# Experts stage of a language-model tower: two-part rounded operands for the centering and the variance

**Trace summary.** The page is one execution under the profiler, slowest core; times in us unless marked ns, Lnnn a source line. Parts: engine busy times, 40 slices in busy tenths (PEclk is TensorE's granted clock), DMA queues, the critical chain, the costliest instruction groups (busy, mean ns, idle before and its releaser), DMA issues. The chain is left out here.

```text
span 1687.5 us, 28702 instructions
## 1 busy us (share of the span) xinstructions
PE 1423.5 (84%) x9388; PEld 763.8 (45%) x9388; DVE 978.3 (58%) x2922; ACT 837.4 (50%) x1372; POOL 319.5 (19%) x322
## 2 busy tenths in 40 slices
PE   2554445979997979996889986999989989999999
PEld 1211113943335934442455554566556643434343
DVE  4231111168885178885677764899735546666665
ACT  1232222147763157775788883666533324444443
POOL 7777770000000000001100002233155400000000
PEclk8755656989998989997799997999989979999999
DMA  3888875200000200002000000111100000000000
GB/s 72 49 75 53 56 52 33 88 24 1 1 1 24 85 1 1 2 1 78 1 2 2 2 2 10 46 48 47 50 1 0 0 1 19 20 25 19 25 19 32
DMA packets 61342, 45.16 MB, mean 27 GB/s; under 512 B 10042, under 2 KB 54211, under 8 KB 61112
## 3 DMA queue, kind: packets, MB, share of 16 engines
q1 hardware_dynamic: 54840, 37.25, 12.8%
q0 software_dynamic: 6400, 6.57, 5.2%
HBM read 21.96 MB, written 6.81 MB: 17 GB/s over the span
## 5 line engine op out<-in xcount | busy, mean ns | idle before, releaser
L493 POOL DMA_INDIRECT e_rows<-in_item_emb_dram,e_ids x200 | 189.0, 945 | 63.3 <-issue 60.3
L812 ACT ACTIVATE f_g<-f_pf,gelu_b 128x400 f32<-128x400 f32 x256 | 139.1, 601 | 18.2 <-PE f_pf L756 16.1
L674 PE MATMUL c_po<-region,toep 100*100 (+3 forms) x1024 | 121.9, 281 | 18.4 <-PEq L449 7.9
L1625 ACT ACTIVATE x_hm<-x_pf,x_b 128x512 f32<-128x512 f32 x100 | 68.7, 687 | 120.2 <-PE x_pf L1551 119.5
L674 PEld LDWEIGHTS c_po<-region,toep 100*100 100x100 f32 (+1 forms) x1024 | 118.5, 177 | 21.8 <-issue 21.6
L541 PE MATMUL e_pz<-ident,e_rows 128*128 128x128 f32 x100 | 26.4, 415 | 115.7 <-DMA e_rows<-in_item_emb_dram,e_ids 115.7
L1679 DVE TENSOR_SCALAR x_hm<-x_pf,x_b 128x512 f32<-128x512 f32 x100 | 75.1, 751 | 75.2 <-PE x_pf L1551 70.2
L756 PE MATMUL f_pf<-f_z,d1c 64*64 64x400 f32 x1024 | 118.5, 536 | 0.0
L858 DVE BATCH_NORM_STATS2 f_stats<-conv_out 100x6 f32<-100x64 f32 x512 | 108.6, 220 | 0.0
L970 POOL TENSOR_TENSOR a_wbase<-a_wbase,ident 128x128 f32<-128x128 f32 x2 | 1.5, 764 | 544.5 <-DMA a_wbase<-in_r_base_dram 544.5
L1551 PE MATMUL x_pf<-x_xn,x_w1c 64*128 64x512 f32 x400 | 101.2, 625 | 0.0
(11 more groups left out here) (252 smaller groups left out, 3158.2 us busy)
## 6 DMA issues: line engine op xcount, KB each, us to landing
toep<-lag_kernels SPq DMA_DIRECT2D x32, 314.1 KB
region<-e_x SPq DMA_DIRECT2D x100, 64.0 KB, 7.8
out_dram<-x_outs SPq DMA_DIRECT2D x25, 256.0 KB, 2.0
r_wa<-expert_w SPq DMA_DIRECT2D x64, 64.5 KB, 1.8
r_wb<-expert_w SPq DMA_DIRECT2D x64, 64.5 KB, 1.8
e_rows<-in_item_emb_dram,e_ids POOLq DMA_INDIRECT x200
expert_w<-in_r_w_dram SPq DMA_DIRECT2D x1, 2193.0 KB, 7.8
e_dft<-in_dft_dram SPq DMA_DIRECT2D x1, 315.6 KB
```

What stands on the lines that cost most here:

```text
L493: pool.indirect_dma_start(rows[:, t % SLOTS, q * HID:(q + 1) * HID], None, D["item_emb"], bass.IndirectOffsetOnAxis(ap=ids[:, token:token ...
L674: mm = pe.matmul(po[k][bank][0:NJ, (2 * po_par + ch) * NB:(2 * po_par + ch + 1) * NB], toep[0:rows, k, 2 * bank + ch, a:a + SEQ - 1:2], G. ...
L812: act.activation(g[:, n % 2, 2 * ck + par, :], pf[2 * ck + par][:, 0:COLS], ACT.Gelu, bias=G.gelu_b[:, layer, ck:ck + 1]).then_inc(gelu_do ...
L1625: act.activation(hm[:, 0, ck, :], pf[0][ck % 2][:, :], ACT.Relu, bias=b1[:, ck:ck + 1]).then_inc(relu0, 1)
```

**Old kernel.**

| what | value |
|---|---|
| time, median of 3 runs | 1691.32 us (1690.0 to 1693.63) |
| the profiled execution, its own time | 1689.31 us |
| its span in the profile | 1687.5 us |
| TensorE (PE) busy | 1423.5 us, 84% |
| VectorE (DVE) busy | 978.3 us, 58% |
| ScalarE (ACT) busy | 837.4 us, 50% |
| GpSimd (POOL) busy | 319.5 us, 19% |
| experts, 1420 to 1660 us: PE busy | 240.00 of 240 us, granted clock 1.00 |
| the same 240 us: DVE, ACT, POOL busy | 151.20, 111.47, 0.00 us |
| experts, 1360 to 1380 us: PE busy | 13.61 of 20 us, granted clock 0.62 |
| x_norm<-by_position,center_m (L1578) x50 | 28.9 us, mean 661 ns |
| x_norm<-x_square,mean_m (L1599) x50 | 30.0 us, mean 684 ns |

**Computes.**

```
def _layernorm(x, axis=-1, eps=1e-05):
    m = jnp.mean(x, axis=axis, keepdims=True)
    v = jnp.var(x, axis=axis, keepdims=True)
    return (x - m) / jnp.sqrt(v + eps)
...
    def _L1_ffn_ref(x, router_w, router_b, W1, b1, W2, b2):
        ...
        logits = xf @ router_w.T + router_b
        idx = jnp.argmax(logits, axis=-1)
        w1t = jnp.take(W1, idx, axis=0)
        h = jnp.einsum('nd,ndh->nh', xf, w1t) + jnp.take(b1, idx, axis=0)
        h = jax.nn.relu(h)
        w2t = jnp.take(W2, idx, axis=0)
        out = jnp.einsum('nh,nhd->nd', h, w2t) + jnp.take(b2, idx, axis=0)
        out = jax.nn.relu(out)
        return out.reshape(x.shape)
...
    h = h + _L1_ffn_ref(_layernorm(h, axis=-1), ...)
    return h
```

**Modification.** The input of each of the two products is written as a rounded part and the remainder, both of type `F32R`, and each product becomes two accumulating ones with a rounded matrix. GpSimd makes both parts of the stream and the remainder of the squares; ScalarE squares the centered tile twice, once to float32 and once to `F32R`. The parts have one buffer each. The class and functions added near the top (`SquareParts`, `act_square_high`, `square_low`, `pe_variance_parts`) are not called.

```diff
+                    dve.tensor_copy(G.mean_r[:], G.mean_m[:])
...
+        square_parts, stream_parts = sb("square_parts", [128, 2, PCOLS], F32R), sb("stream_parts", [128, 2, PCOLS], F32R)
...
+            @block.gpsimd
+            def _(pool):
+                def step(t, k):
+                    n, q = t, t - 1
+                    if exists(n, NT):
+                        tile = stream[:, ds(n * S4, S4), :]
+                        pair = lambda a: a.rearrange("p (j b) -> p j b", b=NB)
+                        at_least(pool, centered_ready, n)
+                        pool.sem_inc(split_begun, 1)
+                        pool.tensor_copy(pair(stream_parts[:, 0, :]), tile).then_inc(stream_high, 1)
+                        pool.wait_ge(stream_high, n + 1)
+                        pool.sem_inc(split_begun, 1)
+                        pool.tensor_tensor(pair(stream_parts[:, 1, :]), tile, pair(stream_parts[:, 0, :]),
+                                           ALU.subtract).then_inc(stream_low, 1)
+                    if exists(q, NT):
+                        pool.wait_ge(square_ready, q + 1)
+                        pool.wait_ge(square_high, q + 1)
+                        at_least(pool, variance_ready, q)
+                        pool.tensor_tensor(square_parts[:, 1, :], square[:, :], square_parts[:, 0, :],
+                                           ALU.subtract).then_inc(square_low, 1)
+                run_steps(pool, NT, 1, step)
+
             @block.tensor
...
                         at_least(pe, log_ready, n)
-                        pe.matmul(norm[:, :], G.center_m[:], stream[:, ds(n * S4, S4), :], start=True,
+                        pe.wait_ge(stream_low, n + 1)
+                        pe.matmul(norm[:, :], G.center_r[:], stream_parts[:, 0, :], start=True, stop=False)
+                        pe.matmul(norm[:, :], G.center_r[:], stream_parts[:, 1, :], start=False,
                                   stop=True).then_inc(centered_ready, 1)
...
                     if exists(n, NT):
-                        pe.wait_ge(square_ready, n + 1)
-                        pe.matmul(norm[:, :], G.mean_m[:], square[:, :], start=True, stop=True).then_inc(variance_ready, 1)
+                        pe.wait_ge(square_high, n + 1)
+                        pe.wait_ge(square_low, n + 1)
+                        pe.matmul(norm[:, :], G.mean_r[:], square_parts[:, 0, :], start=True, stop=False)
+                        pe.matmul(norm[:, :], G.mean_r[:], square_parts[:, 1, :], start=False,
+                                  stop=True).then_inc(variance_ready, 1)
...
                         act.wait_ge(centered_ready, n + 1)
+                        at_least(act, variance_ready, n)
                         act.activation(square[:, :], norm[:, :], ACT.Square).then_inc(square_ready, 1)
+                        act.activation(square_parts[:, 0, :], norm[:, :], ACT.Square).then_inc(square_high, 1)
```

More of the change, by code:

```diff
@@ L230, in act_quad_rstd, with __init__, act_square_high, square_low @@
     act.activation(L.rstd[:, :, :], L.logvar[:, :, :], ACT.Exp, scale=-0.5).then_inc(L.rstd_ready, 1)
+class SquareParts:
+    def __init__(self, ctx, nc, sem, tag, cols):
+        self.parts = ctx.enter_context(nc.sbuf_tensor(f"{tag}_square_parts", [128, 2, cols], F32R))
+        self.high_ready, self.low_ready = sem("q_high_ready"), sem("q_low_ready")
+def act_square_high(act, Q, L, n, bank=0):
+    act.wait_ge(L.centered_ready, n + 1)
+    at_least(act, L.variance_ready, n)
+    act.activation(L.square[:, :], L.centered_banks[bank][:, 0:L.cols], ACT.Square).then_inc(L.square_ready, 1)
+    act.activation(Q.parts[:, 0, :], L.centered_banks[bank][:, 0:L.cols], ACT.Square).then_inc(Q.high_ready, 1)
+def square_low(eng, Q, L, n):
+    eng.wait_ge(L.square_ready, n + 1)
+    eng.wait_ge(Q.high_ready, n + 1)
+    at_least(eng, L.variance_ready, n)
+    eng.tensor_tensor(Q.parts[:, 1, :], L.square[:, :], Q.parts[:, 0, :], ALU.subtract).then_inc(Q.low_ready, 1)
+def pe_variance_parts(pe, G, Q, L, n):
+    pe.wait_ge(Q.high_ready, n + 1)
+    pe.wait_ge(Q.low_ready, n + 1)
+    at_least(pe, L.log_ready, n)
+    pe.matmul(L.variance[:, 0:L.cols], G.mean_r[:], Q.parts[:, 0, :], start=True, stop=False)
+    pe.matmul(L.variance[:, 0:L.cols], G.mean_r[:], Q.parts[:, 1, :], start=False, stop=True).then_inc(L.variance_ready, 1)
 class StreamParts:
@@ L1490, in phase_experts @@
         square, logvar, rstd = (sb(n, [128, PCOLS]) for n in ("square", "logvar", "rstd"))
+        square_parts, stream_parts = sb("square_parts", [128, 2, PCOLS], F32R), sb("stream_parts", [128, 2, PCOLS], F32R)
+        split_begun, stream_high, stream_low = sem("split_begun"), sem("stream_high"), sem("stream_low")
+        square_high, square_low = sem("square_high"), sem("square_low")
         centered_ready, square_ready, variance_ready = sem("centered_ready"), sem("square_ready"), sem("variance_ready")
@@ L1736, in build @@
         G.ident, G.center_m, G.mean_m = sb("ident", [128, 128]), sb("center_m", [128, 128]), sb("mean_m", [128, 128])
-        G.center_r = sb("center_r", [128, 128], F32R)
+        G.center_r, G.mean_r = sb("center_r", [128, 128], F32R), sb("mean_r", [128, 128], F32R)
         G.flip = sb("flip", [NJ, NJ])
```

**Effect.** The edit saved 0.82% of the run time.

The changed kernel takes 1678.15 us (median of 4 runs, 1676.31 to 1679.31), the kernel before 1691.84 us beside it. The ratio is 0.9918, 95% interval 0.9901 to 0.9935: 13.7 us faster, more than twice the 6.3 us that were forecast.

The account below looks back on a forecast made before the run. TensorE was taken to bound the experts stage's steady part; 1691.3 - 15 (shorter products) + 4 (contention) + 5 (filling) = 1685 us, between 1673 and 1699 us, with chance 0.59 of faster by over 0.2%.

Parts of the forecast that it names:

- What bounds the stage: Experts stage, last 320 us: in its steady part TensorE bounds the time, busy 240.00 of 240 us, 12.1 us a step.
- The size of a product's gain: Two float32 products a step become rounded pairs: 0.4 us each, 0.8 us a step, taken as 0.7, 15 us over 22 steps.
- weight loads: Full steps on TensorE: part of the 0.8 us a step may go to them, so 0.7 us was taken.
- The charge for contention: Full steps: VectorE and GpSimd may wait for each other over SBUF tiles; 0.2 us a step charged, 4 us in all.
- GpSimd's three passes: Between centering and variance: 0.65, 1.4 and 1.4 us, about 3.8 us with gaps, against 4.7 us; 0.9 us to spare.
- The filling: Filling of the pipeline: TensorE idles and GpSimd's passes lie open, two or three steps of 2 us each, plus 5 us.
- The strongest way to the other side: Full steps: contention stretches GpSimd's chain 2 us, TensorE waits 1.1 us a step, 1705 us; slower by over 0.2%: chance 0.21.

**Why the prediction was right in direction and low in size.**

In what follows a full step is the time from one tile's variance to the next one's, once the stage's pipeline is full; the filling is the stretch from the stage's first product to the third tile's variance, and the tail is what follows the last one's.

**What bounds the stage: right.** In the full steps TensorE is busy 220.00 of 220 us before and after, at full clock, so what its products no longer take comes out of the time. That is the main cause of the result: each float32 product became two rounded ones that hold TensorE for less time, the step fell from 12.096 to 11.307 us, and 22 such steps give 17.4 us. With only the centering, or only the variance, in two rounded products the step was 11.700 us in both cases, 0.396 us less each (1679.69 and 1682.88 us for the kernel); with all the added work done but the float32 products kept it was 12.095 us, as before the change, and the kernel took 1696.94 us.

**The size of a product's gain: low by 2.4 us.** The forecast took 0.8 us a step from the durations (1.12 us for float32, 0.71 us for two rounded products) and then cut it to 0.7 us, 15 us in all, for weight loads that might not be hidden. There was no row behind the cut; the 0.8 us was right, since 0.79 were measured. Measured from start to next start, the centering fell from 0.91 to 0.56 us and the variance from 1.06 to 0.66 us; with 0.03 us ahead of the centering that is 0.78 of the 0.79 us. The Trainium skill, "FP8 and Floating Point Precision", section TensorE Precision Notes, counts four passes through the array for true FP32. If a rounded part took one pass, two parts would take half; that is an estimate, for the page gives no count for this type. The trace agrees in kind, not in the full half: 0.91 to 0.56 and 1.06 to 0.66 us.

**The charge for contention: wrong by 4 us, the step that failed most.** The forecast computed that GpSimd's three passes would end 0.9 us before TensorE needs them, and charged 0.2 us a step all the same, because VectorE and GpSimd might hold each other up. They do, and it costs a full step nothing: three VectorE passes over two SBUF tiles went from 426 to 720, from 425 to 1426 and from 425 to 873 ns, but the choice of expert is still ready in time, and GpSimd's own passes grew only from 1.26 to 1.45 us, once a step. The chain ended 0.96 us before the variance began. With one more GpSimd pass of 1.27 us put in, 1.45 us with its gap, nearly every step grew by 0.58 us, 0.87 us were hidden, and the kernel took 1692.58 us. This chain, with 0.9 us to spare, doesn't pay a share of each risk; it pays nothing until the 0.9 us are gone.

**The filling: right in size, in part by luck.** Charged 5 us, measured 4.7 us. The forecast had GpSimd's passes lying open in two or three steps. In fact the first two variances waited for them, 7.5 us by TensorE's idle time, and the second variance came 4.3 us later after the shorter products had given something back. What the forecast didn't name is the clock: it came up 31 us into the stage instead of 24, which puts 11.8 instead of 8.9 us of the stretch from the second to the third variance at 1.2 GHz, worth about 1.5 us (an estimate, half the difference); the shorter products of that stretch give about 1 us back. With the remainder of the squares put ahead of the split on GpSimd, and nothing else changed, the waits were shorter, the clock was up after 24 us again, the filling was 29.6 us instead of 33.9 (29.2 before the change), the stage 305.2 instead of 309.3 us, and the kernel took 1674.61 us, ratio 0.9899 (0.9865 to 0.9933) to the kernel before.

**The strongest way to the other side** was a GpSimd chain stretched by 2 us. Contention stretched it by 0.2 us. The forecast's price for that case, 1.1 us a step once 0.9 us of slack are used, was sound: the step that was made 1.45 us longer in its chain paid 0.58 us, where 0.5 would follow from 0.9 us of slack.

Summed with the measured terms: -17.4 + 4.7 - 0.4 (tail) = -13.1 us in the stage, against -6 us forecast; 2.4 us of the gap are the product's gain, 4 us the contention, the rest the filling and the tail.

**What to carry to other kernels.**

Where the bounding engine shows no gap over hundreds of microseconds, work out the slack of each chain that feeds it, and charge that chain either nothing or what exceeds the slack; an allowance for contention spread over all steps has no mechanism behind it while the stretched chain still fits, as it did here (3.7 us long, with 4.7 us of room). Cost a pipelined product by the distance between starts, in both forms, and don't cut what the rows give without a row for the cut. Look at the filling apart: there the helper engine's order counted for 4 us, and an idle microsecond of TensorE may be paid twice, once as the wait and once in a later return of its clock; the second was seen here in single traces.

**What the runs showed of the hardware.**

- VectorE and GpSimd held each other up where a VectorE pass with two SBUF inputs met a GpSimd pass. In the changed kernel, by the groups of lines of VectorE from 1420 to 1640 us:

```profile
L1762 DVE TENSOR_TENSOR x_logit<-x_hit,x_tie 128x256 f32<-128x256 f32 x20 | 28.5, 1426 | 0.7
L1767 DVE TENSOR_TENSOR x_onehot<-x_logit,x_first 128x256 bf16<-128x256 f32 x20 | 17.5, 873 | 1.6
...
L1758 DVE TENSOR_TENSOR x_hit<-x_logit,x_top 128x256 f32<-128x256 f32 x19 | 13.7, 720 | 0.6
...
L1764 DVE TENSOR_REDUCE x_first<-x_logit 128x8 f32<-128x256 f32 x20 | 8.4, 420 | 0.7
L1752 DVE TENSOR_TENSOR x_logit<-x_plog,x_rb 128x256 f32<-128x256 f32 x19 | 8.1, 425 | 4.7 <-PE x_plog L1632 4.7
```

and one step of its timeline:

```profile
1509.22 0.61 POOL L1581 CAST x_stream_parts<-by_position 128x512 fp32r x1 [7.83 <-PE x_norm L1639]
1509.38 0.72 DVE L1758 TENSOR_TENSOR x_hit<-x_logit,x_top 128x256 f32<-128x256 f32 x1
...
1510.02 1.27 POOL L1584 TENSOR_TENSOR x_stream_parts<-by_position,x_stream_parts 128x512 fp32r<-128x512 f32 x1 [0.19 <-POOL x_stream_parts L1581]
...
1510.14 1.43 DVE L1762 TENSOR_TENSOR x_logit<-x_hit,x_tie 128x256 f32<-128x256 f32 x1
...
1511.25 1.45 POOL L1590 TENSOR_TENSOR x_square_parts<-x_square,x_square_parts 128x512 fp32r<-128x512 f32 x1
...
1511.60 0.42 DVE L1764 TENSOR_REDUCE x_first<-x_logit 128x8 f32<-128x256 f32 x1
...
1512.15 0.83 DVE L1767 TENSOR_TENSOR x_onehot<-x_logit,x_first 128x256 bf16<-128x256 f32 x1
```

The three passes with both inputs in SBUF (L1758, L1762, L1767) take 720 to 1426 ns instead of 425. The reduction L1764 stays at 420 ns although it runs inside GpSimd's pass. L1752, which reads PSUM and SBUF, stays at 425 too, but it runs before GpSimd begins, so its mean says nothing of contention. The Trainium skill, "SBUF — State Buffer", section Who interferes with whom, says that a VectorE instruction with two SBUF inputs contends with a GpSimd instruction that reads SBUF, and that the second to issue blocks until the first ends. By that rule, the trace agrees: each of the three begins while a GpSimd pass runs and ends 0.27 to 0.28 us after it, at 1510.10 after 1509.83, at 1511.57 after 1511.29 and at 1512.98 after 1512.70 us. The GpSimd pass that begins at 1511.25 us, while L1762 still runs, takes 1.45 us instead of 1.26; with the variance alone changed, where no VectorE pass over two SBUF tiles is under way when it begins, it took 1.27 us on average.

- The same work can meet a different granted clock, microseconds long, after a small edit. With the squares' remainder ahead of the split on GpSimd, TensorE was busy 3.21 and 4.00 us of the stretches 1380 to 1384 and 1384 to 1388 us, and the clock was 0.64 in the second of them and 1.00 in the next. In the changed kernel, with 1.73 and 1.76 us busy, it was 0.50 until 1396 us. A busier stretch did not always mean an earlier clock: with the centering alone changed TensorE was busy 3.31 and 3.21 us of these two stretches, and the clock was up 27 us into the stage; with the variance alone changed it was busy 1.34 and 3.21 us, and the clock was up after 24 us. What sets the moment stays open.
